# Transformed tiles kept in DRAM or computed again, and a ring of two or four blocks in the FFN

**Profile.** One profiled execution on the slowest core, in us unless ns is written; L12 is line 12 of the kernel. 1 busy time (PEld: TensorE's weight loads), 2 busy tenths in 40 slices (PEclk: granted clock), 3 DMA queues, 4 the chain that ended last, 5 costly groups with the idle time before them and its releaser, 6 DMA issues.

```text
span 9028.3 us, 121311 instructions; the slowest of 8 cores (8926.5 to 9028.3 us)
## 1 busy us (share of the span) xinstructions
PE 7633.9 (85%) x45587; PEld 4394.9 (49%) x45587; DVE 3311.5 (37%) x4911; ACT 1886.1 (21%) x3325; POOL 179.1 (2%) x340
## 2 busy tenths in 40 slices
PE   2788888888899999999249988988988988898898
PEld 1344444444444444444235655655655655565555
DVE  6445555554444444444652122122122222212212
ACT  1222222222111111111002222222222222222221
POOL 0000000000000000000000000000000000000000
PEclk9888998988899999999559999999999999999987
DMA  1211111111122222222220000000000000000000
GB/s 59 68 57 66 66 66 66 66 66 59 59 75 70 75 73 72 75 70 69 85 75 13 17 19 20 10 20 20 10 20 20 10 20 20 15 15 20 20 10 10
DMA packets 111345, 393.85 MB, mean 44 GB/s; under 512 B 16399, under 2 KB 16551, under 8 KB 110766
## 3 DMA queue, kind: packets, MB, share of 16 engines
q1 hardware_dynamic: 64174, 218.24, 8.1%
q0 software_dynamic: 46592, 167.84, 4.7%
HBM read 251.78 MB, written 134.23 MB: 43 GB/s over the span
## 4 chain that ended last, share of the span: by engine, by line
PE 79%; DVE 13%; issue 3%; DMA 2%; ACT 2%; DVEq 1%; ACTq 0%; SPq 0%; POOL 0%; POOLq 0%
PE P_K L64 28%; PE P_V L64 27%; PE P_A L64 11%; PE P_SP L64 9%; DVE ar L64 6%; PE P_T L64 4%; DVE sm L64 3%; DVE B L64 2%; DMA a<-xtscr 2%; DVE a L64 1%; DVE AW L64 1%; DVEq L60 1%; ACT a L64 0%; ACT B L64 0%; DVEq L63 0%
## 5 line engine op out<-in xcount | busy, mean ns | idle before, releaser
L64 DVE TENSOR_TENSOR B<-ar,B 128x256 bf16<-128x256 f32 (+1 forms) x1152 | 591.8, 514 | 3140.6 <-ACT B L64 3114.4
L64 PE MATMUL P_K<-AW,a 128*128 128x512 bf16 x6144 | 1467.3, 402 | 16.2 <-DMA a<-xtscr 16.0
L64 PE MATMUL P_V<-AW,a 128*128 128x512 bf16 x6144 | 1378.1, 385 | 0.0
L64 PE MATMUL P_K<-AW,B 128*128 128x512 bf16 x4096 | 1094.2, 391 | 185.3 <-DVE B L64 182.1
L64 PE MATMUL P_T<-id,ar 128*128 128x128 f32 x2816 | 528.2, 347 | 793.2 <-DVE ar L64 446.6
L64 PE MATMUL P_V<-AW,B 128*128 128x512 bf16 x4096 | 1095.5, 391 | 0.0
L64 PE MATMUL P_A<-a,AW 128*128 128x256 bf16 x8192 | 1021.9, 280 | 55.7 <-DVE a L64 55.7
L64 PEld LDWEIGHTS P_K<-AW,a 128*128 128x128 bf16 x6144 | 622.7, 103 | 810.9 <-issue 234.3
L64 PE MATMUL P_SP<-a,AW 128*128 128x256 bf16 x8192 | 997.8, 276 | 0.0
L64 PEld LDWEIGHTS P_V<-AW,a 128*128 128x128 bf16 x6144 | 597.4, 99 | 772.4 <-issue 149.9
L64 PEld LDWEIGHTS P_A<-a,AW 128*128 128x128 bf16 x8192 | 821.6, 101 | 290.4 <-issue 91.9
(11 more groups left out here) (62 smaller groups left out, 3005.7 us busy)
## 6 DMA issues: line engine op xcount, KB each, us to landing
ar<-x SPq DMA_DIRECT2D x128, 512.0 KB, 4.4
nxtscr<-a POOLq DMA_DIRECT2D x64, 512.0 KB, 3.7
xtscr<-a POOLq DMA_DIRECT2D x64, 512.0 KB, 5.9
ar<-W POOLq DMA_DIRECT2D x64, 512.0 KB, 5.7
a<-nxtscr SPq DMA_DIRECT2D x64, 512.0 KB, 3.6
a<-xtscr SPq DMA_DIRECT2D x64, 512.0 KB, 4.5
x2scr<-ar POOLq DMA_DIRECT2D x64, 512.0 KB, 5.0
ar<-W SPq DMA_DIRECT2D x64, 512.0 KB, 3.8
```

The lines of the kernel that those rows point to most:

```text
L64: ins = getattr(h, meth)(*args, **kw)
```

**Timings so far.**

- time, median of 2 executions: 9525.44 us (9213.85 to 9837.02)
- the profiled execution's own time: 9030.31 us
- its span, slowest core: 9028.3 us
- spans of the 8 cores: 8926.5 to 9028.3 us
- busy: PE, DVE, ACT: 7633.9 us (85%), 3311.5 us (37%), 1886.1 us (21%)
- first stage, 320 to 2250 us: PE busy 1674.20 of 1930 us, granted clock 0.87
- second stage, 2250 to 4300 us: PE busy 1858.58 of 2050 us, granted clock 0.93
- FFN weights, 4300 to 4900 us: PE busy 314.00 of 600 us, granted clock 0.65
- FFN, 4900 to 9028 us: PE busy 3686.39 of 4128 us, granted clock 0.93
- matmuls P_A<-a,AW (128x256): x8192, 1021.9 us busy
- matmuls P_SP<-a,AW (128x256): x8192, 997.8 us busy
- matmuls P_K<-AW,a and P_V<-AW,a (128x512): x6144 each, 1467.3 and 1378.1 us busy
- transposes P_T<-id,ar (128x128 f32): x2816, 528.2 us busy

**Computes.**

```python
nx = (x - mu) * lax.rsqrt(var + EPS) * gamma + beta
q, k, v = (nx @ Wq.T + bq), (nx @ Wk.T + bk), (nx @ Wv.T + bv)   # 16 heads of 64
q, k = softmax(q, -1), softmax(k, -1)                           # over the 64 of a head
attention = einsum('bnhd,bnhl->bhdl', k, v)                      # 64 x 64 per head
y = einsum('bnhd,bhdl->bnhl', q, attention)
x = layernorm(x + x @ Wh.T + bh + y)
# W1, W2 are rounded to -1, 0, 1 by their mean magnitude
h = relu(x @ Wq1.T + b1)                                         # 4096 wide
out = layernorm(x + h @ Wq2.T + b2)
```

**Modification.** The first stage no longer transposes x and stores nothing in the scratch. The second stage computes nx again from x and the saved scale and bias, and transposes nx and x of the next tile between the transposes of q and the product with the attention matrix. The projections go through one half of the output at a time instead of alternating the halves. In the FFN the ring has four slots instead of two. The two new slots are the transposes' PSUM buffers, and four up-projection blocks are issued ahead. All matmuls signal a semaphore; before, some groups signalled only at their end.

```diff
@@ -84,8 +84,6 @@
         w_d[nm] = nc.dram_tensor(nm, shp, F32, kind="ExternalInput").ap()
     out_d = nc.dram_tensor("out", [B, T, D], F32, kind="ExternalOutput").ap()
     x2_d = nc.dram_tensor("x2scr", [B, T, D], F32, kind="Internal").ap()
-    nxt_d = nc.dram_tensor("nxtscr", [B * T // P, P, 2048], BF16, kind="Internal").ap()
-    xt_d = nc.dram_tensor("xtscr", [B * T // P, P, 2048], BF16, kind="Internal").ap()
     row_d = nc.dram_tensor("rowscr", [D], F32, kind="Internal").ap()
 
     sd = Sched()
...
@@ -205,13 +202,12 @@
             for k, src in enumerate(srcs):
                 w = [need(("pt", b))] + list(waits) if k == 0 else []
                 ev = sd.op("tensor", "transpose", out=PT[b][:, k * 128:(k + 1) * 128],
-                           in_=src, identity=ident, waits=w,
-                           inc=("pe" if k == len(srcs) - 1 else None))
+                           in_=src, identity=ident, waits=w, inc="pe")
             return b, ev, len(srcs)
 
-        def evac_quad_split(b, ev_tr, n, dst_hi, dst_lo, extra=()):
+        def evac_quad_split(b, ev_tr, n, dst_hi, dst_lo):
             eh = sd.op("scalar", "copy", out=dst_hi, in_=PT[b][:, 0:n * 128],
-                       waits=[ev_tr] + list(extra), inc="s")
+                       waits=[ev_tr], inc="s")
             e = sd.op("vector", "tensor_tensor", out=dst_lo,
                       in0=PT[b][:, 0:n * 128], in1=dst_hi, op=ALU.subtract,
                       waits=[eh], inc="v")
@@ -376,32 +372,30 @@
             slot = WSLOT[wn]
             pw = RPART[wn]
             last = None
-            first = True
-            for kc in range(DC):
-                for ws_, lhs in ((slot, lhs_hi), (slot + 1, lhs_hi),
-                                 (slot, lhs_lo)):
-                    for nh in range(2):
+            for nh in range(2):
+                first = True
+                for part, lhs in ((0, lhs_hi), (1, lhs_lo), (2, lhs_hi)):
+                    wslot = slot + (1 if part == 2 else 0)
+                    for kc in range(DC):
                         last = sd.op("tensor", "matmul",
                                      out=dst_psum[:, nh * 512:(nh + 1) * 512],
                                      lhsT=lhs[:, kc * 128:(kc + 1) * 128],
-                                     rhs=wsl(ws_, kc, nh * 512, 512),
-                                     start=(kc == 0 and ws_ == slot and lhs is lhs_hi),
-                                     stop=False, skip_group_check=True,
-                                     waits=(waits if first else []), inc=None)
+                                     rhs=wsl(wslot, kc, nh * 512, 512),
+                                     start=first, stop=False,
+                                     skip_group_check=True,
+                                     waits=(waits if first else []), inc="pe")
                         first = False
-            for nh in range(2):
                 sd.op("tensor", "matmul", out=dst_psum[:, nh * 512:(nh + 1) * 512],
                       lhsT=ones16[pw:pw + 1, 0:128],
                       rhs=biasrows[pw:pw + 1, nh * 512:nh * 512 + 512],
                       start=False, stop=False, tile_position=(pw, 0),
-                      skip_group_check=True, inc=None)
+                      skip_group_check=True, inc="pe")
                 last = sd.op("tensor", "matmul",
                              out=dst_psum[:, nh * 512:(nh + 1) * 512],
                              lhsT=ones16[pw:pw + 1, 0:128],
                              rhs=biasrows[pw:pw + 1, 1024 + nh * 512:1536 + nh * 512],
                              start=False, stop=True, tile_position=(pw, 0),
-                             skip_group_check=True,
-                             inc=("pe" if nh == 1 else None))
+                             skip_group_check=True, inc="pe")
             return last
 
         def softmax(psum, y, ebuf_ap, tag_waits):
@@ -518,42 +512,19 @@
                 srcs = [AR[2 + y][:, (4 * q + k) * 128:(4 * q + k + 1) * 128]
                         for k in range(4)]
                 b, evt, n = trans_quad(srcs, id32[:], waits=[evs["nx", i]])
-                quads.append((b, evt, n))
+                quads.append((b, evt, n, q))
             return quads
 
         def trans_nx1_evac(i, quads):
-            y = i % 2
-            g = need("t1st") or []
             last = None
-            for q, (b, evt, n) in enumerate(quads):
+            for b, evt, n, q in quads:
                 last = evac_quad_split(b, evt, n,
                                        nxT_hi[:, q * 512:(q + 1) * 512],
-                                       nxT_lo[:, q * 512:(q + 1) * 512],
-                                       extra=g)
-            lastx = None
-            for q in range(2):
-                srcs = [AR[y][:, (4 * q + k) * 128:(4 * q + k + 1) * 128]
-                        for k in range(4)]
-                b, evt, n = trans_quad(srcs, id32[:], waits=[evs["x", i]])
-                lastx = evac_quad_split(b, evt, n,
-                                        xT_hi[:, q * 512:(q + 1) * 512],
-                                        xT_lo[:, q * 512:(q + 1) * 512],
-                                        extra=g)
+                                       nxT_lo[:, q * 512:(q + 1) * 512])
             evs["nxT", i] = last
-            evs["xTe", i] = lastx
-            protect(("ar", y), lastx)
 
         def trans_nx1(i):
             trans_nx1_evac(i, trans_nx1_pe(i))
-
-        def store_t1(i):
-            y = i % 2
-            e1 = dma("gpsimd", f"snx{y}", nxt_d[i], A16[:, 0:2048],
-                     waits=[evs["nxT", i]])
-            e2 = dma("gpsimd", f"sxt{y}", xt_d[i], A16[:, 2048:4096],
-                     waits=[evs["xTe", i]])
-            evs["t1st", i] = [e1, e2]
-            protect("t1st", [e1, e2])
 
         def emitB1(j):
             y = j % 2
@@ -562,7 +533,6 @@
                         [evs["nxT", j]] + ev_wready["Wk"] + [need("P_K")])
             ev_v = proj(P_V, nxT_hi, nxT_lo, "Wv",
                         ev_wready["Wv"] + [need("P_V")])
-            store_t1(j)
             quads = trans_nx1_pe(j + 1) if j + 1 < NT else None
             ev_exp, ev_sub, ev_r = softmax(P_K, y, AR[6 + y][:, :], [ev_k])
             protect("P_K", ev_sub)
...
@@ -643,25 +610,34 @@
             ev_x = dma("sync", f"lx{y}", AR[y][:, :], x_d[b, r:r + P, :],
                        waits=[need(("ar", y))])
             evs["x", i] = ev_x
-
-        def load_t2(i):
+            ev_nx = sd.op("vector", "tensor_scalar", out=AR[2 + y][:, :],
+                          in0=AR[y][:, :], scalar1=st_sc[:, i:i + 1],
+                          scalar2=st_bi[:, i:i + 1], op0=ALU.mult, op1=ALU.add,
+                          waits=[ev_x, need(("ar", 2 + y))], inc="v")
+            evs["nx", i] = ev_nx
+
+        def trans_pair2(i):
             y = i % 2
-            ev_l1 = dma("sync", f"ln{y}", A16[:, 0:2048], nxt_d[i],
-                        waits=evs["t1st", i] + [need("a16p2")])
-            ev_l2 = dma("sync", f"lt{y}", A16[:, 2048:4096], xt_d[i],
-                        waits=evs["t1st", i])
-            evs["xT", i] = [ev_l1, ev_l2]
+            last = None
+            for src, dhi, dlo, sev in ((AR[2 + y], nxT_hi, nxT_lo, evs["nx", i]),
+                                       (AR[y], xT_hi, xT_lo, evs["x", i])):
+                for q in range(2):
+                    srcs = [src[:, (4 * q + k) * 128:(4 * q + k + 1) * 128]
+                            for k in range(4)]
+                    b, evt, n = trans_quad(srcs, id32[:], waits=[sev])
+                    last = evac_quad_split(b, evt, n,
+                                           dhi[:, q * 512:(q + 1) * 512],
+                                           dlo[:, q * 512:(q + 1) * 512])
+            evs["xT", i] = last
+            protect(("ar", 2 + y), last)
 
         def emitB2(j):
             y = j % 2
             b = j // TPB
             ev_q = proj(P_K, nxT_hi, nxT_lo, "Wq",
-                        evs["xT", j] + ev_wready["Wq"] + [need("P_K")])
+                        [evs["xT", j]] + ev_wready["Wq"] + [need("P_K")])
             ev_h = proj(P_V, xT_hi, xT_lo, "Wh",
                         ev_wready["Wh"] + [need("P_V")])
-            protect("a16p2", ev_h)
-            if j + 1 < NT:
-                load_t2(j + 1)
             ev_exp, ev_sub, ev_r = softmax(P_K, y, AR[6 + y][:, :], [ev_q])
             protect("P_K", ev_sub)
             ev_qsm = sd.op("vector", "tensor_tensor",
@@ -682,6 +658,8 @@
                 last_ev = evac_quad_split(bk, evt, n,
                                           q16[:, q * 512:(q + 1) * 512],
                                           q16[:, 1024 + q * 512:1024 + (q + 1) * 512])
+            if j + 1 < NT:
+                trans_pair2(j + 1)
             ev_y = None
             for c in range(DC):
                 for lo, ro in ((0, 0), (1024, 0), (0, 1024)):
...
@@ -851,16 +828,19 @@
```

(39 more changed lines are left out.)

**After the run.** The edit saved 1.3% of the run time.

| | before | after |
|---|---|---|
| fastest execution | 9040.90 us | 8927.60 us |
| median of all | 9757.60 us (16 executions) | 9500.97 us (17) |
| profiled execution | 9030.31 us | 8969.18 us |
| spans of its 8 cores, mean | 8998.9 us | 8915.2 us |

The ratio of after to before is 0.9865, 95% interval 0.981 to 0.992: 1.35% faster. In most executions of either kernel one or both dies ran at a lower granted clock, which lifts both medians by several hundred us, and the ratio leaves those out.

What follows compares the result with a forecast made beforehand. Outside weight preparation TensorE was taken to set the time. Terms of -147 + 205 - 109 - 40 gave about -90 us on the profiled 9030 us; with unprofiled runs higher, 9020 us was predicted, 8 in 10 between 8850 and 9330 us.

Steps and rivals of the forecast that it cites:

- the one from the profile to the time of the other executions: From the profiled 9030 us, less about 90 us, to the predicted 9020 us, because unprofiled runs lay higher.
- within 2%: Whole kernel: time within 2% of before, chance 0.53; faster by over 2% 0.25, slower by over 2% 0.22.
- First stage: First-stage tile boundaries: without the x transposes the K projection starts earlier, 2.3 us less per tile, -147 us.
- Second stage: Second-stage tile boundaries: four more quads through two buffers delay the projection, +3.2 us per tile, +205 us.
- the softmax: Second stage: the recomputed nx delays softmax by some 2 us, less than its slack.
- FFN: 31 FFN boundaries: two more P_A/P_SP blocks run inside VectorE's epilogue, -3.5 us each, -109 us.
- The removed stores and loads: Scratch stores and loads of the tile stages: they lie off the path, so removing them gains nothing.
- The projection's order and signals: Projections' new order and the signal on every matmul: 0.
- The granted clock: All stages: the clock rises where a gap closes and falls where one grows, together about -40 us.

**Why the prediction was wrong, and where it was right.**

The forecast was 9020 us with a range of 8850 to 9330 us, and 17 executions had a median of 9500.97 us; 11 of them lie above the range. The step that failed is the one from the profile to the time of the other executions. The sum was 9030 - 90 = 8940 us, and 80 us were added because unprofiled executions "lay higher". The two known then, 9213.85 and 9837.02 us, lay 184 and 807 us above the profiled one. The executions showed in its place: with 14 more, the kernel before had a median of 9757.60 us and a fastest of 9040.90 us, and the median of the changed kernel lies 532 us above its profiled 8969.18 us. The clock goes with it. In the execution of 9500.97 us four cores spanned 9458.8 to 9499.0 us at mean granted clocks of 0.84 to 0.86, and the other four 9092.8 to 9127.4 us at 0.89 to 0.90; in the profiled one the clocks are 0.915 to 0.928. What lowers the clock in one execution and not in another stays open.

Of the difference, -90 us in 9030 (a ratio of 0.990) was forecast and a ratio of 0.9865 measured, with an interval of 0.981 to 0.992. Right as well was that the change is within 2%. How near the difference came is partly luck, as the terms below missed in both directions and the measured difference holds clock effects that were in no term.

The main cause of the outcome: the change makes two stages shorter and one longer, and they nearly cancel. Per core, in the two profiled executions, the first stage gave 136 us and the FFN 105 to 121 us, and the second stage took 172 us back. Without the stretches of lower clock in the first stage the three are 82, 105 and 160 us, and about 27 us of gain are left. These three figures are estimates from the steps that read nearly the same on most cores. That each part of the change acts on its own stage is shown by the parts run alone. With the FFN's ring alone a pair of tiles took 129.48 us in place of 132.9 and the second stage stayed at 29.10 us per tile. With the tile stages alone they took 31.31 and 31.87 us per tile and the FFN stayed at 132.94 us.

- First stage, forecast 2.3 us less per tile because the x transposes leave the path between the nx split and the K projection. The path got shorter, as forecast: the projection now starts 0.15 us after the last subtraction, where it was 2.73 us. With the x quads taken out of the kernel before and 1 MB per tile still stored, the stage took 31.00 us per tile, so the transposes were the cause and not the DRAM scratch. But a tile outside the stretches of lower clock gained only 1.30 us (32.11 to 30.81), because the K projection now starts at the lower clock, granted 0.50 around its start: its 48 matmuls took 12.30 us with the x quads taken out, and 10.53 and 11.68 us in two tiles of the kernel before. The stage's average fell by 2.16 us with the help of stretches in which the kernel before ran at a lower clock; that this is near 2.3 is luck.
- Second stage, forecast 3.2 us more per tile because six quads go through two PSUM buffers: 2.73 us measured on average, 2.54 us over steps without such stretches. The way from the q transposes to the next projection grew from 5.1 to 7.7 us. With the nx quads sent through two other PSUM banks the projection started 1.2 us earlier and the stage fell from 31.84 to 30.12 us per tile, more than half of the loss. Of these 1.72 us, 1.2 are the earlier start; the rest goes with the clock, 1.00 instead of 0.97.
- In the same step, the softmax was to be delayed by 2 us, within its slack. At the boundary read, nx waited 4.54 us for x in VectorE's order, and the row maximum started at 3011.59, some 3.6 us after P_K was ready. From 2600 to 4200 us, about 50 tiles, TensorE waited for the q tile 23 to 28 times on four cores, 11.9 to 14.3 us in all, and 4 to 9 times on the other four, 2.4 to 4.3 us. The delay was larger than forecast and used up the slack, at 0.05 to 0.3 us per tile.
- FFN, forecast 3.5 us less per pair because two more up-projection blocks run under VectorE's epilogue: 3.4 us measured, on the six cores that had read 132.9 us. TensorE's wait for P_V fell from 134.0 to 4.0 us and its wait for the first split stayed, 164.4 and 168.0 us.
- The removed stores and loads, forecast to lie off the path: true of the stores, as the run that kept them shows. For the transposed x that the second stage loaded, TensorE had waited 0.1 to 0.3 us per tile.
- The projection's order and signals, forecast 0: the sum was nearly right and the reason was not. The order costs 0.2 us per projection, 11.62 us against 11.43 us. With four projections per tile and 64 tiles it would be 50 us if it were paid in full. Each half of the output now ends in its own two bias matmuls, and the stream is broken twice; that this is where the 0.2 us go was not run alone. Signals on every matmul cost nothing: matmuls stood 0.218 us apart with them and without. With the old order back in the changed kernel the two tile stages together fell by only 20 us.
- The granted clock, forecast to rise where a gap closes and to fall where one grows, 40 us less together: it rose from 0.87 to 0.93 in the first stage and, against the forecast, from 0.94 to 0.97 in the second although the gap there is longer. No run gives the 40 us by themselves. The share is also not what counts: in the first stage it rose, and yet the low stretch moved out of the wait into the K projection and cost time there. In the second stage TensorE does sixteen transposes more in the gap and is not silent in it for as long at a time: the longest single waits there are 1.2 to 1.8 us by core, where they were 2.5 us. That this is what keeps the clock was argued, not run.

The Trainium skill, page "TensorE: Matmul & The Clock Gate", section "HAM oscillation — how this bites in real kernels", tells of a kernel whose TensorE falls back to the lower clock in every wait of its loop. In that kernel the wait is for a DMA, here it is for VectorE. This case's trace agrees at the first-stage boundaries: in the kernel before, 1430 to 1436 us, the granted clock was 0.51, and 1.00 in the projections from 1406 to 1424 us. Not every wait does it: with four PSUM buffers in the second stage TensorE waited up to 1.8 us at a time there, and the granted clock stayed at 1.00.

**What to carry to other kernels.**

Split the span at its stages and count one recurring event per tile on every core; the periods then add up to the whole difference and show a gain and a loss that a ratio near 1 hides. Compare steps that read the same on most cores, as an average also holds the stretches in which one kernel happened to run at a lower clock. When a wait is removed, look at the clock at which the work behind it then starts. Work moved out of one stage is paid again in another: ask in each what TensorE waits for at the boundary, and how many PSUM buffers stand between it and the engine that frees them, since banks that lie idle in that stage are free buffers. Where executions spread by 10%, forecast the ratio from the rows and the absolute time from the spread.

**What the hardware showed that was not expected.**

A tile's period can be held by TensorE's clock instead of by its work. In the first stage the changed kernel, the same with the projections in their old order (0.4 us less per tile) and the kernel before without its x quads all had a median step of 30.72 to 30.77 us on their cores, and 30.79 to 30.82 us in the undisturbed steps; only the mean clock differed, 0.93, 0.89 and 0.89. A tile that does less work ran more of it at 1.2 GHz.

The reverse was seen in one stage: with x @ Wh projected one output half at a time in the kernel before, 0.2 us more of work per tile, the second stage took 28.72 us per tile against 29.11 us. The two figures were not taken side by side on one chip, and in the first stage of the same run an undisturbed tile took 0.30 us more, not less.

And the same tile can run in two ways within one stage. Windows of one tile each in the first stage of the kernel before, same core (busy of PE, PEld, DVE, ACT, POOL, then the granted clock, the DMA share and GB/s):

```profile
292.10:324.50 32.40, 28.16 (x171) 13.78 (x169) 16.24 (x23) 7.06 (x9) 1.66 (x5) 0.89 0.20 71
360.30:397.60 37.30, 33.23 (x169) 15.02 (x168) 16.99 (x23) 8.35 (x10) 1.58 (x4) 0.76 0.15 52
```

The same instructions took 32.4 us at a granted clock of 0.89 and 37.3 us at 0.76, in runs of several tiles. Such runs lift the average of its first stage to 33.51 us, where its median step on the 8 cores is 32.1 to 32.9 us. They are seen in the changed kernel too, on two cores and shorter, with tiles of 34 to 36 us. What starts them, and whether the change makes them rarer, stays open.
